# Reordering the start of an attention stage: which stacks, value products and evictions stand ahead of the first scores

## The diff under test

The last transposition of the layer's input and the last two projections come earlier in TensorE's order, among value groups 1 and 2. The first block of q is spread before k, for all four heads and into banks 0 to 3, then the first head of k into the same banks as they are evicted. The second head of k is spread behind the first scores, into banks 4 to 7, and ScalarE evicts all four. Value group 3 follows behind it, and groups 4 to 7 behind the second scores. VectorE copies value group 2 between its two stack evictions. Banks and waits follow the new order; no matmul is added or removed.

```diff
@@ -103,12 +103,11 @@
 MASKS = 4
 LAG = 2
 BY_DMA = 2
-VALUE_BANKS = (0, 6, 4, 0, 6, 4, 6, 4)
+VALUE_BANKS = (0, 6, 7, 4, 5, 6, 4, 5)
 TURN_BANKS = (5, 4, 3, 3)
 PROJECTIONS = [(i, q) for q in range(NQ) for i in (1, 0)]
-PROJECTION_BANKS = (4, 5, 6, 4, 1, 5, 1, 5)
-LATE_VALUES = (6, 7)
-ROUNDS = [(1, h) for h in range(H - BY_DMA)] + [(0, None)]
+PROJECTION_BANKS = (4, 5, 6, 4, 1, 5, 4, 5)
+LATE_VALUES = ((3,), (4, 5, 6, 7))
 MASKED = 1.0e30
 CEILING = 1.0e20
 
@@ -1050,7 +1049,7 @@
                 if n == 4:
                     pe.wait_ge(s_gact, 2 * NQ)
                 if n in (3, 5, 6, 7):
-                    pe.wait_ge(s_lo, {3: 1, 5: 2, 6: 5, 7: 6}[n])
+                    pe.wait_ge(s_lo, {3: 1, 5: 2, 6: 4, 7: 6}[n])
                 pe.matmul(psum[:, PROJECTION_BANKS[n], :], attw[:, PT * i:PT * i + PT], x3T[:, BANK * q:BANK * q + BANK],
                           start=True, stop=True).then_inc(s_prp, 1)
 
@@ -1059,10 +1058,14 @@
                 pe.wait_ge(s_xc, g // 2 + 1)
                 if g == 0:
                     pe.wait_ge(s_gact, 2 * NQ - 1)
-                elif g in (1, 2):
-                    pe.wait_ge(s_lo, g + 2)
+                elif g == 1:
+                    pe.wait_ge(s_lo, 3)
+                elif g == 2:
+                    pe.wait_ge(s_xn, NQ)
+                elif g <= 5:
+                    pe.wait_ge(s_stackA, 2 * (NQ - 1) + g - 2)
                 else:
-                    pe.wait_ge(s_vc, {3: 1, 4: 2, 5: 3, 6: 5, 7: 6}[g])
+                    pe.wait_ge(s_vc, g - 2)
                 for j in range(2):
                     t = 2 * g + j
                     ins = pe.matmul(psum[:, VALUE_BANKS[g], 256 * j:256 * j + 256], x3T[:, PT * t:PT * t + PT],
@@ -1095,32 +1098,43 @@
             project(4)
             project(5)
             value_products(1)
+            turn_x3(3)
+            project(6)
             value_products(2)
-            turn_x3(3)
-            value_products(3)
-            project(6)
             project(7)
-            value_products(4)
-            value_products(5)
+
+            def spread_block(i, h, q, bank):
+
+                for low in range(2):
+                    at = (H * (2 * i + low) + h) * PT
+                    ins = pe.matmul(psum[:, bank, :], spread_to[:, at:at + PT], parts_of[i][low][:, BANK * q:BANK * q + BANK],
+                                    start=low == 0, stop=low == 1)
+                ins.then_inc(s_spread, 1)
+
             pe.wait_ge(s_rep, 16)
-            pe.wait_ge(s_lo, 2 * NQ)
-            pe.wait_ge(s_vc, 4)
-            for n, (i, head) in enumerate(ROUNDS):
-                for c in range(NQ):
-                    if n >= 1:
-                        if c == NQ - 1:
-                            pe.wait_ge(s_stackV, n)
-                        else:
-                            pe.wait_ge(s_stackA, 3 * (n - 1) + c + 1)
-                    h, q = (head, c) if i else (c, 0)
-                    for low in range(2):
-                        at = (H * (2 * i + low) + h) * PT
-                        ins = pe.matmul(psum[:, c, :], spread_to[:, at:at + PT],
-                                        parts_of[i][low][:, BANK * q:BANK * q + BANK], start=low == 0, stop=low == 1)
-                    ins.then_inc(s_spread, 1)
+            pe.wait_ge(s_lo, 5)
+            pe.wait_ge(s_vc, 1)
+            for h in range(H):
+                spread_block(0, h, 0, h)
+            for q in range(NQ):
+                if q == NQ - 1:
+                    pe.wait_ge(s_stackV, 1)
+                    pe.wait_ge(s_lo, 7)
+                else:
+                    pe.wait_ge(s_stackA, q + 1)
+                spread_block(1, 0, q, q)
+
+            def spread_second_head():
+
+                pe.wait_ge(s_lo, 8)
+                pe.wait_ge(s_vc, 3)
+                for q in range(NQ):
+                    spread_block(1, 1, q, 4 + q)
 
             def scores(i):
                 t, h = divmod(i, H)
+                if i == 1:
+                    pe.wait_ge(s_stackA, 2 * (NQ - 1) + NQ)
                 if i == H - BY_DMA:
                     pe.wait_ge(s_kspread, 16 * 4 * BY_DMA)
                 for a in range(2):
@@ -1162,14 +1176,16 @@
                 pe.wait_ge(s_avc, t + 1)
                 pe.transpose(psum[:, 7, PT:2 * PT], avT, eye).then_inc(s_avt, 1)
 
-            pe.wait_ge(s_stackA, len(ROUNDS) * (NQ - 1))
-            pe.wait_ge(s_stackV, len(ROUNDS))
+            pe.wait_ge(s_stackA, 2 * (NQ - 1))
+            pe.wait_ge(s_stackV, 2)
             steps = NT * H
             for i in range(steps + LAG + 3):
                 if i < steps:
                     scores(i)
                 if i == 0:
-                    for g in LATE_VALUES:
+                    spread_second_head()
+                if i < len(LATE_VALUES):
+                    for g in LATE_VALUES[i]:
                         value_products(g)
                 if i == LAG:
                     pe.wait_ge(s_vc, NT // 2)
@@ -1745,18 +1761,15 @@
             low_part(4)
             low_part(5)
             copy_values(1)
-            copy_values(2)
-            copy_values(3)
             low_part(6)
             low_part(7)
-            copy_values(4)
-            copy_values(5)
-            for n, (i, head) in enumerate(ROUNDS):
-                ve.wait_ge(s_spread, NQ * n + NQ)
-                target = ks[:, head, BANK * (NQ - 1):BANK * NQ] if i else qs[:, NQ - 1, 0:BANK]
-                ve.tensor_copy(target, psum[:, NQ - 1, :]).then_inc(s_stackV, 1)
-
-            ve.wait_ge(s_vc, 6)
+            ve.wait_ge(s_spread, NQ)
+            ve.tensor_copy(qs[:, NQ - 1, 0:BANK], psum[:, NQ - 1, :]).then_inc(s_stackV, 1)
+            copy_values(2)
+            ve.wait_ge(s_spread, 2 * NQ)
+            ve.tensor_copy(ks[:, 0, BANK * (NQ - 1):BANK * NQ], psum[:, NQ - 1, :]).then_inc(s_stackV, 1)
+
+            ve.wait_ge(s_vc, 3)
             ve.tensor_tensor(wb_out, wb_rows[:, 0:PT], wb_rows[:, 2 * PT:3 * PT], ALU.add)
             settle(ve.tensor_tensor(wb_skip, wb_rows[:, PT:2 * PT], wb_rows[:, 2 * PT:3 * PT], ALU.subtract))
 
@@ -1825,8 +1838,8 @@
                         step(ended)
                 if i < steps:
                     mask_and_min(i)
-                if i == 0:
-                    for g in LATE_VALUES:
+                if i < len(LATE_VALUES):
+                    for g in LATE_VALUES[i]:
                         copy_values(g)
                 if LAG <= i < steps + LAG:
                     copy_turned(i - LAG)
@@ -2117,15 +2130,22 @@
                                     scale=rstd[1][:, t:t + 1])
             ins.then_inc(s_x3A, 1)
             high_part(4)
+            copy_x3(3)
             high_part(5)
-            copy_x3(3)
             high_part(6)
             high_part(7)
-            for n, (i, head) in enumerate(ROUNDS):
-                for c in range(NQ - 1):
-                    ac.wait_ge(s_spread, NQ * n + c + 1)
-                    target = ks[:, head, BANK * c:BANK * c + BANK] if i else qs[:, c, 0:BANK]
-                    ac.activation(target, psum[:, c, :], ACT.Copy).then_inc(s_stackA, 1)
+
+            def copy_spread(n, target, bank):
+
+                ac.wait_ge(s_spread, n + 1)
+                ac.activation(target, psum[:, bank, :], ACT.Copy).then_inc(s_stackA, 1)
+
+            for h in range(H - 1):
+                copy_spread(h, qs[:, h, 0:BANK], h)
+            for q in range(NQ - 1):
+                copy_spread(NQ + q, ks[:, 0, BANK * q:BANK * q + BANK], q)
+            for q in range(NQ):
+                copy_spread(2 * NQ + q, ks[:, 1, BANK * q:BANK * q + BANK], 4 + q)
             steps = NT * H
             for i in range(steps + LAG + 6):
                 t, h = divmod(i, H)
```

## What the kernel has to compute

```python
q = (x @ Wq + bq).reshape(n, H, C)
k = (x @ Wk + bk).reshape(n, H, C)
v = (x @ Wv + bv).reshape(n, H, C)
attn = jnp.einsum('nhc,mhc->hnm', q, k) / np.float32(np.sqrt(C))
mask = adj == 0.0
neg = jnp.where(mask[None], -jnp.inf, attn)
m = jnp.max(neg, axis=-1, keepdims=True)
...
alpha = e / jnp.where(denom == 0.0, 1.0, denom)
out = jnp.einsum('hnm,mhc->hnc', alpha, v)
out = jnp.transpose(out, (1, 2, 0)).reshape(n, C * H)
x_r = x @ Ws + bs
beta = jax.nn.sigmoid(jnp.concatenate([out, x_r, out - x_r], axis=-1) @ Wb)
return beta * x_r + (1.0 - beta) * out
```

## The kernel as it stood

| what | value |
|---|---|
| time, median of 3 runs | 998.61 us (998.08 to 998.98) |
| profiled execution | 999.73 us, its span 998.0 us |
| TensorE matmul busy | 851.2 us (85%) |
| VectorE busy | 627.7 us (63%) |
| ScalarE busy | 523.9 us (52%) |
| chain that ended last, by engine | PE 56%, DVE 15%, ACT 10%, issue 9%, POOL 7%, DMA 3% |

### Profiler output for the unedited kernel

The page is one execution under the profiler, slowest core; times in us unless marked ns, Lnnn a source line. Parts: engine busy times, 40 slices in busy tenths (PEclk is TensorE's granted clock), DMA queues, the critical chain, the costliest instruction groups (busy, mean ns, idle before and its releaser), DMA issues.

```text
span 998.0 us, 15654 instructions
## 1 busy us (share of the span) xinstructions
PE 851.2 (85%) x5557; PEld 589.7 (59%) x5558; DVE 627.7 (63%) x2344; ACT 523.9 (52%) x920; POOL 226.1 (23%) x289
## 2 busy tenths in 40 slices
PE   6566576674787899999999999999899999999995
PEld 5456565563685455544545444444677777777774
DVE  5998798879966661110110112346788989898985
ACT  3877687764746420000000004124688888888885
POOL 1777767777774000000000000003000000000000
PEclk9575667555677799999999999999999999999998
DMA  5343334542322115423323400001820101010101
GB/s 188 130 128 105 110 110 134 123 108 48 93 57 69 36 43 189 127 76 113 116 83 117 125 23 14 10 0 43 178 77 25 43 22 45 22 44 23 44 2 44
DMA packets 32287, 77.00 MB, mean 77 GB/s; under 512 B 7504, under 2 KB 15056, under 8 KB 29776
## 3 DMA queue, kind: packets, MB, share of 16 engines
q1 hardware_dynamic: 25152, 60.77, 19.7%
q0 software_dynamic: 7056, 15.22, 6.6%
HBM read 60.23 MB, written 10.49 MB: 71 GB/s over the span
## 4 chain that ended last, share of the span: by engine, by line
PE 56%; DVE 15%; ACT 10%; issue 9%; POOL 7%; DMA 3%; SPq 0%; ACTq 0%; DVEq 0%; POOLq 0%
PE psum L962 19%; POOL pool_high L537 7%; PE psum L978 6%; PE psum L1144 4%; PE psum L1156 4%; DVE masked_scores L1771 4%; ACT masked_scores L2150 3%; PE psum L927 3%; PE psum L1130 3%; PE psum L688 3%; PE psum L630 2%; PE psum L915 2%; DMA pool_high<-d_rows_dram,column 2%; ACT diag L1940 2%; DVE pool_low L1310 1%
## 5 line engine op out<-in xcount | busy, mean ns | idle before, releaser
L537 POOL DMA_INDIRECT pool_high<-d_rows_dram,column x216 | 212.3, 983 | 96.6 <-issue 61.9
L962 PE MATMUL psum<-adjT,pool_low 128*128 128x512 f32 x384 | 166.3, 592 | 0.0
L1144 PE MATMUL psum<-ident,masked_scores 128*128 128x128 f32 x1024 | 130.3, 276 | 10.2 <-ACT pool_high L2146 5.7
L2150 ACT ACTIVATE masked_scores<-masked_scores,pool_high 128x2048 f32<-128x2048 f32 x64 | 128.6, 2010 | 16.8 <-DVE pool_high L1771 16.5
L688 PE MATMUL psum<-diag,pool_high 128*128 128x128 f32 x324 | 75.0, 409 | 66.0 <-ACT pool_high L1947 61.9
L1144 PEld LDWEIGHTS psum<-ident,masked_scores 128*128 128x128 f32 x1024 | 113.8, 140 | 26.2 <-ACT pool_high L2146 8.1
L962 PEld LDWEIGHTS psum<-adjT,pool_low 128*128 128x128 f32 x384 | 72.3, 190 | 87.5 <-issue 87.5
L688 PEld LDWEIGHTS psum<-diag,pool_high 128*128 128x128 f32 x324 | 65.7, 302 | 74.4 <-ACT pool_high L1947 47.8
L1656 DVE SCALAR_TENSOR_TENSOR pool_low<-psum,pool_low 128x512 f32<-128x512 f32 x12 | 8.3, 692 | 157.2 <-PE psum L962 157.2
L2006 ACT ACTIVATE pool_low<-psum 128x512 f32<-128x512 f32 x20 | 11.7, 595 | 169.6 <-PE psum L908 169.6
L1771 DVE CUSTOM_DVE_ANT_0 masked_scores<-psum,penalties_in 128x1024 f32<-128x1024 f32 x64 | 78.5, 1226 | 27.1 <-PE psum L1130 26.6
(11 more groups left out here) (308 smaller groups left out, 1517.3 us busy)
## 6 DMA issues: line engine op xcount, KB each, us to landing
pool_high<-in_adj_dram SPq DMA_DIRECT2D x16, 1024.0 KB, 5.0
pool_high<-in_adj_dram SPq DMA_DIRECT2D x32, 512.0 KB, 5.0
penalties_in<-penalties_dram SPq DMA_DIRECT2D x16, 512.0 KB, 3.4
penalties_dram<-penalties_low SPq DMA_DIRECT2D x16, 256.0 KB, 2.3
penalties_dram<-penalties_high SPq DMA_DIRECT2D x16, 256.0 KB, 4.9
pool_high<-d_rows_dram,column POOLq DMA_INDIRECT x216
k_stack<-qk_parts SPq DMA_DIRECT2D x8, 256.0 KB, 5.0
q_stack<-q_high SPq DMA_DIRECT2D x8, 192.0 KB, 4.3
```

Of the source, the lines that this page charges most:

```text
L537: gp.indirect_dma_start(out=gath[:, u % RING, j, :], out_offset=None, in_=d_rows, in_offset=bass.IndirectOffsetOnAxis(ap=column_for(n)[:, ...
L962: ins = pe.matmul(psum[:, 4 + n % 2, :], term_rows[k - 1][:, m, :], adjT[:, m, BANK * q:BANK * q + BANK], start=m == 0, stop=m == NT - 1)
L1144: ins = pe.transpose(psum[:, 4 + n % 3, PT * j:PT * j + PT], masked[:, i % MASKS, PT * m:PT * m + PT], eye)
L2150: ac.activation(masked[:, i % MASKS, :], masked[:, i % MASKS, :], ACT.Exp, scale=-1.0, bias=row_min[:, i % 4, 1:2], accum_out=den[:, t, h: ...
```

## A guess before measuring

ScalarE was taken as the limit from 716 us and TensorE from 729.81. Gains of 2.0 and 2.2 us less 0.4 gave 3.8; less 2.0 for copies, 1.8: 998.6 - 1.8 = 996.8 us, range 995.5 to 998.4.

## Measured

The edit hardly moved the run time (-0.29%).

The changed kernel takes 995.6 us (median of 9 runs, 993.25 to 996.56) against 998.45 us of the kernel before on the same chip (9 runs, 997.14 to 999.99). The ratio is 0.9971, with a 95% interval of 0.9962 to 0.998: it is faster by 0.29%, or 2.9 us.

What follows compares the result with a forecast made beforehand.

Steps and rivals of the forecast that it cites:

- a value copy between two evictions: On VectorE, among the stack evictions ahead of the first scores: one value copy now stands between two, costing about 0.4 us.
- The early start: First spread on TensorE: with two value groups and the last low parts out of its way, starts about 700.4, 2.0 us earlier.
- A round behind the scores: One of three spread rounds goes behind the first scores, gaining 2.2 us; its delay of the second scores hides behind VectorE's work.
- The copies given back: VectorE between the first masks: five value groups instead of two behind the first scores add 6 x 0.34 = 2.0 us.
- The shift reaches the end: From the stage's beginning on: ScalarE, then TensorE, is nearly always busy, so a constant shift should reach the end.
- The transfers land in time: Stacks that transfers fill: should land in time, since the transfers start a little earlier too; no size given.
- The other side: Behind second scores TensorE and VectorE alternate, ScalarE's second-head copies meet the first exponential; third step later, about 1001 us; slower 0.07.

## Review

### Why the prediction was right, and which of its terms were mis-sized

**The outcome.** The prediction was 996.8 us, 1.8 us under the time before, with a range of 995.5 to 998.4. Measured were 995.6 us, inside the range but near its lower end, and 2.9 us under the 998.45 us of the kernel before (ratio 0.9971, interval 0.9962 to 0.998). That it lies inside is in part luck: it is 0.1 us above the lower end, and the interval of the ratio is 0.9 us wide to either side. "The same" had been given 0.49 and "faster" 0.44. The kernel is faster by 0.29%, and the interval of the ratio does not reach 1.

**The main cause.** All times here are counted from the norm of the last quarter of the layer's input, the last event that both kernels do alike. The first spread of the stacks no longer waits for the last three low parts (what VectorE writes of each projection), and the value products no longer stand in its way, so that it starts 4.9 us after that norm instead of 7.6 us: right behind the last projection, and no longer right behind the last low part. The attention behind it keeps most of this to the end. With the wait for all eight low parts put back and nothing else changed, the spread started 2.2 us later and the time from the norm to the end grew from 300.8 to 302.7 us, 1.9 of the 2.4 us that the change wins there (303.2 us before). Both halves, the wait and the place of the value products, are needed. With value groups 3 to 5 ahead of the spread again the same time was 303.4 us, and with only the value groups moved and the old order and wait kept it was 304.5 us.

**The sum.** The prediction added 2.0 us for the earlier start of the spread and 2.2 us for a round less ahead of the scores, and took off 0.4 us for a value copy between two evictions and 2.0 us for the copies behind the scores: 1.8 us. Measured were 2.7 us for the start, 1.5 us from there to the first scores (5.1 us instead of 6.6), and 1.6 us lost up to the mask of the fourth step: 2.6 us, of which 2.4 reach the end. The mechanism is the one that was forecast; the sum came out 0.6 us short because the start was put too small and the copies too dear, and the round, put too large, made up for a part of that.

**The early start: the mechanism right, the size short.** The prediction put the start of the spread 2.0 us earlier; it was 2.7 us. It put the first scores 3.8 us earlier; they were 4.2 us. The 0.4 us for the value copy were put too low for a group, which is two copies 0.34 us apart, and yet cost nothing: VectorE was through with them and waited 0.47 us for TensorE before the next eviction.

**A round behind the scores: too large.** A round fills four banks with spread stacks, which ScalarE and VectorE evict. The prediction counted one of three rounds as 2.2 us, a third of the time from the first spread to the first scores, and held that its cost behind the scores hides. With the round put back ahead of the scores in the banks that it had, the first scores came 1.8 us later, but only 1.0 us reached the end: behind the scores the round had not been hidden, but had delayed the mask of the second step by 0.5 us. With the round put back ahead of the scores in banks of its own, the first scores came 0.8 us later and 0.3 us reached the end. What made a round dear was mainly the wait for evictions of shared banks, and less its matmuls. This term was over-sized by about a fifth at the first scores and by a factor of two at the end.

**The copies given back: too large.** The prediction subtracted 2.0 us for three more value groups that VectorE copies behind the scores. The four groups between the masks of the second and the third step took from 707.74 to 710.45 us, 2.7 us, so VectorE did lose that there; but from the third step's mask to the fourth's it took 3.07 us instead of 4.05 us. The second exponential now runs on ScalarE while VectorE copies (from 707.86 us), and ScalarE is free when the first probabilities are transposed: it waited 1.33 us for them, where in the kernel before their eviction came behind the second exponential, and the mask of the fourth step stands behind VectorE's share of that eviction. About 1.0 us came back in this way. The first scores were 4.18 us earlier and the fourth step's mask 2.59 us, so the net price was 1.6 us.

**The shift reaches the end: right.** The mask of the fourth step comes 2.6 us earlier and the end 2.4 us. In the runs with one wait put back, with the round put back and with the value groups alone moved, that mask moved by 1.9, 1.3 and 1.1 us and the end by 1.9, 1.0 and 1.3 us.

**The transfers land in time: right, but narrowly.** The earlier projections let the transfers that fill the other two heads of k start 5.3 us after the norm instead of 6.7 us. With fewer copies ahead of the third scores these waited for the transfers until 17.8 us; had the transfers started 1.4 us later, that would be 19.2 us, an estimate, and later than the 18.7 us at which the changed kernel starts its third scores.

**The other side did not come.** The feared alternation of TensorE and VectorE was there in small (TensorE waited 0.36 us for a value copy ahead of the last value group), and ScalarE's copies of the second head (from 702.38 us, 2.06 us long), with a table load of 1.28 us behind them that before the change ran while ScalarE waited, held up the first exponential until 705.75 us. But it ended as the mask of the second step did, at about 707.8 us, and nothing waited for it.

**What lies outside the sum.** Of the 2.9 us, the profiled executions show 2.4 us from the norm to the end. The rest is no larger than the half-width of the interval, 0.9 us, and the stage ahead moved the norm between 690.7 and 695.3 us in eight executions of the same instructions. The 6.5 us between the two profiled spans would have misled: 4.1 us of them lie ahead of the change.

**What stays open.** The run with value groups 3 to 5 ahead of the spread uses two banks for the three groups and starts its spread 0.9 us later than the kernel before did, so the price of the value groups' place cannot be read from it to better than that. No run puts the last transposition and the last two projections back to their old place, or the spread of k ahead of q. With the value groups alone moved in the kernel before, the last projection ended 6.03 us after the norm, and in the changed kernel 5.47 us, so an estimate is that the earlier place of the projections gives about 0.6 of the 2.7 us at the start. Each time from the norm to the end comes from one execution; those with one wait put back and with the value groups alone moved come from another chip than those of the other four edits. Up to the first spread, executions of kernels that are alike there agree to 0.02 us (4.91 us in four of them, 7.63 and 7.65 us in two), but between the fourth step's mask and the end the differences shift by up to 0.3 us, so that a difference of 0.3 us at the end decides nothing. The times of whole runs are no finer: their intervals part the changed kernel from the runs with the round put back into shared banks, with the values ahead and with the values alone moved, but not from the other three.

### What to carry to other kernels

When a stage is bound from its first steps to its end, look for what its first instruction waits for, and ask of each wait and each piece of work ahead of it whether that instruction needs it: here one wait for operands of a later block and products that are needed only five steps on stood in the way, and lifting both won 2.4 us. With either of them left in place at most 0.5 us of that remained. A round of matmuls ahead of its consumer delayed it by 0.8 us in accumulator banks of its own and by 1.8 us in shared ones, where it waits for evictions too. To judge a gain of a few us where an earlier stage scatters by as much, measure from the last event that the edit cannot have moved.

### What was not expected of the hardware

The stage ahead of the last layers, with its indirect gathers, scatters: the same instructions ended between 690.7 and 695.3 us. Its granted TensorE clock differs little between the two kernels: from 100 to 300 us its mean is 0.63 of the full 2.4 GHz in the kernel before and 0.62 in the changed one, between the two levels of 1.2 and 2.4 GHz.

The transfers that fill the third and fourth head of k are the next limit: with fewer copies ahead of them the third scores waited 1.09 us for them, until 17.8 us after the norm; the changed kernel starts its third scores at 18.7 us. What makes the stage ahead scatter is not shown by any run.
